# Attention run batch by batch between feed-forward chunks instead of ahead of them

**Profile.** One profiled execution on the slowest core, in us unless ns is written; L12 is line 12 of the kernel. 1 busy time (PEld: TensorE's weight loads), 2 busy tenths in 40 slices (PEclk: granted clock), 3 DMA queues, 4 the chain that ended last, 5 costly groups with the idle time before them and its releaser, 6 DMA issues.

```text
span 409.3 us, 5896 instructions
## 1 busy us (share of the span) xinstructions
PE 390.3 (95%) x2078; PEld 203.6 (50%) x2078; DVE 227.5 (56%) x436; ACT 154.9 (38%) x247; POOL 111.0 (27%) x99
## 2 busy tenths in 40 slices
PE   7879969889999999999999999999999999999995
PEld 7545545446454444455444445644444564444445
DVE  4899999995754444454444444544443364444335
ACT  3554757648753333112333311133332013333201
POOL 0526254362331253100333320033332003333200
PEclk9598989999999999999999999999999999999999
DMA  6837451415000000004000001310000121000011
GB/s 207 304 146 257 166 208 47 170 53 192 2 0 0 2 0 2 26 26 150 8 2 0 2 0 51 110 43 0 0 0 0 51 89 65 0 0 0 0 51 51
DMA packets 10638, 25.37 MB, mean 62 GB/s; under 512 B 1536, under 2 KB 3072, under 8 KB 10624
## 3 DMA queue, kind: packets, MB, share of 16 engines
q1 hardware_dynamic: 10192, 25.17, 17.4%
q10 hardware_dynamic: 432, 0.02, 0.1%
HBM read 20.99 MB, written 4.19 MB: 62 GB/s over the span
## 4 chain that ended last, share of the span: by engine, by line
PE 77%; DVE 15%; issue 3%; ACT 2%; DMA 1%; SPq 1%; DVEq 0%; ACTq 0%
PE psum L754 48%; PE psum L867 24%; DVE xn L537 2%; DVE xn_hi L543 2%; PE psum L765 2%; DVE stats L492 2%; DMA wqkv_sb<-in_wqkv 1%; DVE row_max L551 1%; DVE pt_sb L589 1%; DVE rs_u L524 1%; DVE wqkv_lo L684 1%; DVE probs L564 1%; ACT xnT L349 1%; ACT probs L372 1%; PE psum L823 1%
## 5 line engine op out<-in xcount | busy, mean ns | idle before, releaser
L331 POOL TENSOR_TENSOR hid_sb<-wqkv_sb,hid_sb 128x512 f16<-128x512 f32 x56 | 64.6, 1154 | 210.9 <-ACT hid_sb L406 210.9
L628 DVE SCALAR_TENSOR_TENSOR xn<-xn,psum 128x512 f32<-128x512 f32 x56 | 38.5, 687 | 108.8 <-ACT xn L403 108.8
L867 PE MATMUL psum<-down_w,hid_sb 128*128 128x512 f16 (+1 forms) x560 | 97.6, 336 | 0.0
L754 PE MATMUL psum<-xn_hi,gate_w 128*128 (+1 forms) x224 | 84.9, 379 | 0.0
L754 PE MATMUL psum<-xn_lo,gate_w 128*128 (+1 forms) x224 | 84.9, 379 | 0.0
L754 PE MATMUL psum<-xn_hi,up_w 128*128 (+1 forms) x224 | 84.9, 379 | 0.0
L754 PE MATMUL psum<-xn_lo,up_w 128*128 (+1 forms) x224 | 84.9, 379 | 0.0
L867 PEld LDWEIGHTS psum<-down_w,hid_sb 128*128 128x128 f16 x560 | 54.8, 98 | 43.0
L406 ACT ACTIVATE hid_sb<-wqkv_sb 128x512 f16<-128x512 f32 x56 | 35.3, 630 | 86.0 <-DVE wqkv_sb L633 86.0
L403 ACT ACTIVATE xn<-psum,tanh_scale 128x512 f32<-128x512 f32 x56 | 38.5, 687 | 43.0 <-PE psum L754 43.0
L633 DVE SCALAR_TENSOR_TENSOR wqkv_sb<-xn,hid_scale,psum 128x512 f32<-128x512 f32 x56 | 41.9, 748 | 2.0
(11 more groups left out here) (112 smaller groups left out, 413.9 us busy)
## 6 DMA issues: line engine op xcount, KB each, us to landing
x_sb<-in_x SPq DMA_DIRECT2D x32, 256.0 KB, 3.4
hid_sb<-in_gate_t SPq DMA_DIRECT2D x4, 896.0 KB, 5.4
hid_sb<-in_up_t SPq DMA_DIRECT2D x4, 896.0 KB, 6.3
hid_sb<-in_down_t SPq DMA_DIRECT2D x4, 896.0 KB, 4.7
out<-xnT SPq DMA_DIRECT2D x12, 256.0 KB, 2.0
out<-xnT SPq DMA_DIRECT2D x8, 128.0 KB, 1.7
wqkv_sb<-in_wqkv SPq DMA_DIRECT2D x2, 384.0 KB, 5.5
wo_sb<-in_wo SPq DMA_DIRECT2D x1, 256.0 KB, 5.8
```

The costliest lines, as they stand in the source:

```text
L331: nc.gpsimd.tensor_tensor(hid_lo[:, c, :], hidden[:, c % 2, :], hid_hi[:, c, :], ALU.subtract).then_inc(lo_made, 1)
L628: nc.vector.scalar_tensor_tensor(out=gate_act[:, c % 2, :], in0=gate_tanh[:, c % 2, :], scalar=1.0, in1=gate_bank(c), op0=ALU.add, op1=ALU ...
L754: last = nc.tensor.matmul(out, stationary, moving, start=(n == 0), stop=(n == len(terms) - 1))
L867: last = nc.tensor.matmul(down_bank(n, lo, hi), half[:, c, bass.ts(t, P)], down_w[:, c, lo:hi], start=(c == 0 and half is hid_hi), stop=(c ...
```

**Old kernel.**

| what | before |
| --- | --- |
| time, median of 3 runs (lowest, highest) | 410.97 us (410.63, 411.96) |
| span of the profiled execution | 409.3 us |
| TensorE (PE) busy | 390.3 us, 95% |
| VectorE (DVE) busy | 227.5 us, 56% |
| ScalarE (ACT) busy | 154.9 us, 38% |
| GpSimd (POOL) busy | 111.0 us, 27% |
| VectorE's two steps of a chunk, mean of one | 687 ns and 748 ns |
| layer norm of batch 0 (xn) made at | 12.4 us |
| last matmul ends, last VectorE step ends | 405.16 us, 407.2 us |

**Computes.**

```python
x = attn_x                               # [4, 512, 512] float32
xn = layernorm(x)                        # no affine part
# s: one head of width 128 over 512 tokens
q, k, v = split(xn @ Wqkv + bqkv)        # Wqkv [512, 384]
s = softmax(q @ k.T / sqrt(128)) @ v @ Wo + bo
# g: gated feed-forward with ternary weights, FF = 1792
gate_w = gate_t * gate_s[:, None]; up_w = up_t * up_s[:, None]; down_w = down_t * down_s[:, None]
hidden = silu(xn @ gate_w.T) * (xn @ up_w.T)
g = silu(hidden @ down_w.T)
out = x + s * g
```

**Modification.** There are now no hardware loops, and a batch is handled from start to end before the next. Batch b does 14 chunks; after chunk 4 it computes q, after 5 k, after 6 v, after 7 and 8 the scores, after 11 the transposes of the probabilities, after 13 their product with v. The projection by Wo comes between the first and second down tile, the transposes of the next batch's xn after the second. The layer norm of the next batch is computed by VectorE late in the chunks. In batch 0 the weights arrive in 11 groups: seven of two chunks' columns of gate and up, four of down, in four stage buffers, and ScalarE converts a group between chunks. The values xn_hi are rounded by ScalarE directly from PSUM, xn_lo made by VectorE from PSUM (before: a float32 copy by ScalarE, the rounding by VectorE, the difference by GpSimd); v is split in the same way. x stays in two buffers until its output is made and is read once. Only the last batch stores its last tile in halves. The warm-up is 44 matmuls instead of 28.

```diff
-    WARM_UP = 28
+    WARM_UP = 44
+    Q_SLOT, K_SLOT, V_SLOT = 4, 5, 6
+    SCORE_SLOTS = {7: (0, 1), 8: (2, 3)}
+    NORMALIZE_SLOTS = {9: (0, 1), 10: (2, 3)}
+    PT_SLOT, PV_SLOT = 11, 13
+    def pieces(b):
+        whole = [(t, 0, H) for t in range(TT)]
+        return whole if b < B - 1 else whole[:-1] + [(TT - 1, 0, H // 2), (TT - 1, H // 2, H)]
+    GROUPS = [("gu", 0), ("gu", 1), ("gu", 2), ("gu", 3), ("down", 0), ("gu", 4), ("down", 1), ("gu", 5),
+              ("down", 2), ("gu", 6), ("down", 3)]
+    CAST_SLOTS = [-1, 0, 2, 4, 5, 6, 6, 8, 9, 10, 12]
+    STAGES = 4
+    def casts_for_chunk(c):
+        return 2 * (GROUPS.index(("gu", c // 2)) + 1)
...
 # SyncE
+            def load_weights(g):
+                kind, k = GROUPS[g]
+                if g >= 2:
+                    sp.wait_ge(w_cast, 2 * (g - 1))
+                for i in range(2):
+                    s = (2 * g + i) % STAGES
+                    if kind == "gu":
+                        rows = (gate_rows, up_rows)[i][:, :, bass.ts(k, 2 * P)]
+                        dst = w_stage[:, s, :].rearrange("p (c f) -> p c f", c=HC)
+                    else:
+                        rows = down_t[k][:, bass.ts(i, FF // 2)]
+                        dst = w_stage[:, s, 0:FF // 2]
+                    sp.dma_start(dst, rows).then_inc(w_loaded[s], 16)
...
 # ScalarE
+            def take_xn_hi(b, bank):
+                for j in range(HC):
                     act.wait_ge(xt_full, b * HC + (j + 1))
+                    nc.scalar.activation(xn_hi[:, b % 2, j, :], bank(j), ACT.Copy).then_inc(xhi_made, 1)
...
+            cast_weights(0)
+            take_xn_hi(0, first_xt_bank)
+            for b in range(B):
                 for c in range(FC):
+                    gate_chunk(b, c)
+                    if b == 0:
+                        for g in range(1, len(GROUPS)):
+                            if CAST_SLOTS[g] == c:
+                                cast_weights(g)
+                        if c == 1:
+                            take_squares()
+                        if c == 3:
+                            take_wqkv_hi(0)
+                            take_wqkv_hi(1)
+                        if c == 4:
+                            take_wqkv_hi(2)
...
+                    if c in SCORE_SLOTS:
+                        exponentials(b, SCORE_SLOTS[c])
+                    if c == PT_SLOT:
+                        take_pt_hi(b)
...
 # TensorE
+            for b in range(B):
                 for c in range(FC):
+                    gate_chunk(b, c)
+                    if b == 0 and c == 2:
+                        norms()
+                    if c == Q_SLOT:
+                        project(b, 0, Q_BANK, q_full)
+                    if c == K_SLOT:
+                        project(b, 1, K_BANK, k_full)
+                    if c == V_SLOT:
+                        project_v(b)
+                    if c in SCORE_SLOTS:
+                        scores(b, SCORE_SLOTS[c])
+                    if c == PT_SLOT:
+                        transpose_probs(b)
+                    if c == PV_SLOT:
+                        probs_times_v(b)
+                down_tile(b, 0)
+                project_o(b)
+                down_tile(b, 1)
+                if b + 1 < B:
+                    transpose_next_xn(b + 1)
+                for n in range(2, len(pieces(b))):
+                    down_tile(b, n)
```

More of the change, by code:

```diff
@@ L301, in _, with take_qk_lo @@
                                     base=0, pattern=[[-1, P]], channel_multiplier=1).then_inc(identity_made, 1)
[L303 to L313, removed]
+            def take_qk_lo(b, n):
+                pool.wait_ge(qk_hi_made, b * 2 + (n + 1))
+                nc.gpsimd.tensor_tensor(qkv_lo[:, n, :], qk_f32[:, n, :], qkv_hi[:, n, :],
+                                        ALU.subtract).then_inc(qk_lo_made, 1)
@@ L323, in _, with take_hidden_lo @@
[L323 to L330, removed]
+            def take_hidden_lo(b, c):
+                pool.wait_ge(hi_made, b * FC + (c + 1))
                 nc.gpsimd.tensor_tensor(hid_lo[:, c, :], hidden[:, c % 2, :], hid_hi[:, c, :],
                                         ALU.subtract).then_inc(lo_made, 1)
[L334 to L337, removed]
@@ new lines, in cast_weights @@
+            def cast_weights(g):
+                kind, k = GROUPS[g]
+                for i in range(2):
+                    s, use = (2 * g + i) % STAGES, (2 * g + i) // STAGES
+                    act.wait_ge(w_loaded[s], 16 * (use + 1))
+                    if kind == "gu":
+                        dst = (gate_w, up_w)[i][:, :, bass.ts(k, 2 * P)]
+                        src = w_stage[:, s, :].rearrange("p (c f) -> p c f", c=HC)
+                    else:
+                        dst = down_w[:, bass.ts(i, FC // 2), bass.ts(k, H // B)]
+                        src = w_stage[:, s, 0:FF // 2].rearrange("p (c h) -> p c h", c=FC // 2)
+                    nc.scalar.activation(dst, src, ACT.Copy).then_inc(w_cast, 1)
@@ L373, in exponentials, with take_pt_hi, evacuate_o @@
                                          scale=score_scale[:], accum_out=row_sum[:, t:t + 1]).then_inc(exp_made, 1)
-            def take_pt_hi(b, chunks):
-                for j in chunks:
+            def take_pt_hi(b):
+                for j in range(TT):
                     act.wait_ge(pt_full, b * TT + (j + 1))
                     nc.scalar.activation(pt_hi[:, j, :], pt_bank(j), ACT.Copy).then_inc(pt_hi_made, 1)
-            def evacuate_o(b, bank):
+            def evacuate_o(b):
                 act.wait_ge(o_full, b + 1)
@@ L487, in _, with layernorm_stats @@
             LN_STEPS = 14
-            def layernorm_stats(b, tiles=range(TT)):
-                for t in tiles:
-                    dve.wait_ge(x_loaded[t], (b + 1) * 16)
-                    last = nc.vector.bn_stats(stats[:, t, :], x_sb[:, t, :])
-                if t == TT - 1:
-                    last.then_inc(ln_step, 1)
+            def layernorm_stats(b):
+                for t in range(TT):
+                    dve.wait_ge(x_loaded[b % 2][t], 16 * (b // 2 + 1))
+                    last = nc.vector.bn_stats(stats[:, t, :], x_sb[:, b % 2, t, :])
+                last.then_inc(ln_step, 1)
             def layernorm_variance(b):
@@ L513, in layernorm_variance, with layernorm_newton @@
                                         ALU.mult, ALU.add).then_inc(ln_step, 1)
-            def layernorm_newton(b, steps=range(3)):
-                for k in steps:
+            def layernorm_newton(b):
+                for k in range(3):
                     dve.wait_ge(ln_step, b * LN_STEPS + (5 + 3 * k))
@@ L740, in _ @@
-            finish_attn(B - 1, last_wo_bank)
-            for c in range(6, FC):
-                gate_chunk(0, c)
-            finish_group(0)
-            with dve.Fori(1, B) as i:
-                for c in range(FC):
-                    gate_chunk(i, c)
-                finish_group(i)
+            layernorm_apply(0)
+            scale_gate_up()
+            take_xn_lo(0, first_xt_bank)
+            for b in range(B):
+                for c in range(FC):
+                    gate_chunk(b, c)
+                    if b == 0:
+                        if c == 2:
+                            scale_attention_weights()
+                        if c == 3:
+                            take_wqkv_lo(0)
+                        if c == 4:
+                            take_wqkv_lo(1)
+                            dve.wait_ge(norm_step, 3)
+                            scale_scores_and_rows()
+                            take_wqkv_lo(2)
+                        if c == 5:
+                            scale_rows()
+                        if c == 6:
+                            take_wo_lo()
+                    if c == Q_SLOT:
+                        take_qk_hi(b, 0)
+                    if c == K_SLOT:
+                        take_qk_hi(b, 1)
+                    if c == V_SLOT:
+                        take_v_lo(b)
+                        if b + 1 < B:
+                            layernorm_stats(b + 1)
+                    if c in SCORE_SLOTS:
+                        t, u = SCORE_SLOTS[c]
+                        row_maximum(b, t)
+                        negate_maximum(b, t)
+                        row_maximum(b, u)
+                        negate_maximum(b, u)
+                    if c in NORMALIZE_SLOTS:
+                        t, u = NORMALIZE_SLOTS[c]
+                        invert_sum(b, t)
+                        invert_sum(b, u)
+                        normalize(b, t)
+                        normalize(b, u)
+                    if c == PT_SLOT:
+                        take_pt_lo(b)
+                    if c == PT_SLOT + 1 and b + 1 < B:
+                        layernorm_variance(b + 1)
+                    if c == PV_SLOT:
+                        split_o(b)
+                if b + 1 < B:
+                    layernorm_newton(b + 1)
+                    layernorm_apply(b + 1)
```

(178 more changed lines are left out.)

645 lines of the change are left out of this document (233 added, 412 removed).

**After the run.** Faster: a run takes 3.2% less time than it did.

The changed kernel takes 398.75 us (median of 4 runs, 397.83 to 399.16); the kernel before takes 411.39 us beside it (median of 4, 410.63 to 411.96). The ratio is 0.968, 95% interval 0.9663 to 0.9697: 12.6 us faster, 3.2%. The profiled execution has a span of 397.3 us.

A forecast was written before the change was run, and what follows sets the result against it. TensorE was taken to bound the kernel: 366.8 us of work, first chunk at 13.4 us and 4.2 us tail make 384 us; some 12 us of waits and 3 us more give span 399.5, time 401 us, range 393 to 409.

The forecast's parts named there:

- TensorE work without waits is 366.8 us: Whole kernel: four batches of 72.5 + 19.7 us on TensorE, less 2 us of first transposes, are 366.8 us.
- The later batches hide their attention; I add 3 us for them and the clock: Later batches: attention sits between chunks, where VectorE and ScalarE have room; 3 us added, also for lower clock after waits.
- ScalarE's queue makes TensorE wait 12 us in the first batch, at chunks 2, 3, 4, 10 and 12: First batch: weight conversions between chunks, 22 us, share ScalarE's queue with squares and exponentials; TensorE waits some 12 us.
- the walk: First batch: going through the slots of conversions, squares and exponentials in one ScalarE queue; some 12 us of TensorE waits.
- The first chunk starts at 13.4 us: Start of the kernel: xn is made at 12.4 us and turned, so the first chunk can start at about 13.4 us.
- The span comes to 399.5 us: Whole kernel: 384 us with no wait, some 12 us of waits and 3 us added; the time 1.7 us above the span.
- The feared way to be slower: First batch: weight transfers and ScalarE's queue hold up nearly every chunk, with low clock; 28 us, 414 us; slower 0.07.

**Why the prediction was right, and where its terms were off.**

The forecast was 401 us, range 393 to 409; 398.75 us was measured, 12.6 us under the 411.39 of the kernel before. The main cause of the gain: the attention of a batch, run by itself, was paced by VectorE's queue and left TensorE waiting; put between chunks it is hidden behind TensorE's own work. A full pass of the old attention loop took 25.76 us with VectorE busy for 24.7 of them; the same attention adds 19.2 us to a batch now (91.7 us less 72.5 for its 336 feed-forward matmuls at 3.45/16 us), which is its TensorE time. From its first transposes (12.02 us) to its last matmul (405.16 us) the old kernel spent 393.1 us on 367.0 us of TensorE work, 26 us too many. Two full passes make 13.1 of them, and they took the same time at a granted clock of 0.93 and of 1.00. About 11 lie before the first full pass (12.02 to 37.96 us, for about 15 us of TensorE work), where VectorE was busy 92% and the clock was also low, 0.75; how much each made there was not separated. About 2 lie behind the last pass. The changed kernel spends 13.6 us above its TensorE work, in its first batch, and the difference, 12.5 us, is the gain. With all attention pieces of a batch in one block after the last chunk, everything else unchanged, the kernel took 438.67 us: without the placing, the batch by batch order and the lighter steps together lose 27 us to the kernel before. The new order of the weight transfers and conversions, and reading x once, were not tried by themselves.

Point by point:

- **"TensorE work without waits is 366.8 us."** Right, 1.5 us high. The forecast left out the first batch's transposes; counted so, the trace has 365.3 us (three times 91.7 and 90.2), and 367.0 with them. The attention of a batch takes 19.2 us of TensorE, 19.7 were forecast.
- **"The later batches hide their attention; I add 3 us for them and the clock."** Right on the hiding: the second and third batch have no wait at all, with VectorE at 60%. The clock cost 1.7 us, in the first batch: chunk 3 took 5.1 us instead of 3.5, with the granted clock at 0.66 from 30 to 35 us.
- **"ScalarE's queue makes TensorE wait 12 us in the first batch, at chunks 2, 3, 4, 10 and 12."** Right in kind, somewhat high. The recorded waits there are 1.5 us (chunk 2), 1.6 (before chunk 3), 3.7 (chunk 10) and 1.9 (the probabilities, before chunk 12), 8.7 us; chunk 4 had none. From its first chunk on the first batch took 104.6 us, 12.9 more than a later one, where 15 were forecast for waits and clock. Besides the waits and the 1.7 us of the clock, 0.9 are the first chunk's matmuls, which follow ScalarE's rounding piece by piece, 0.7 the matmuls of the norms, which only this batch has, and 0.9 small pauses. With the conversions of the down weights cut to a seventh the time fell by 3 us and the last two waits to 1.8 and 0.7. What the walk missed is VectorE's part: 2.45 us of statistics for the next batch stand before its share of chunk 7, and hold up ScalarE and so the conversion behind it. They come late because VectorE's queue had first stood for 4.09 us at a half of v that ScalarE made only after four conversions.
- **"The first chunk starts at 13.4 us."** Off by 1.5 us: it starts at 14.95. The transposes begin at 12.55 us and take 1.75 us, and ScalarE's rounding comes behind them; the forecast allowed 1 us for both. The longer warm-up is not the reason: with 28 matmuls the transposes began at 11.18 us but took 3.5 us at the low clock, and the first chunk started at 14.85.
- **"The span comes to 399.5 us."** It was 397.3: 14.95 to the first chunk, 365.3 of TensorE work, 12.9 of waits, clock and the rest, and 4.2 of tail. The start came out 1.5 us later than forecast, the TensorE work 1.5 us shorter and the losses 2.1 us smaller. That the first two cancel is luck.
- **The feared way to be slower, weight transfers and the low clock holding up each chunk,** did not come. Only two chunks waited for a conversion, ScalarE waited for a transfer of weights for 0.9 us in all, before the first chunk, and where TensorE waited for a conversion at 70 us ScalarE had just been idle for VectorE.

What the forecast did not ask is why VectorE was the slower engine of the old phases. Part of it was GpSimd. Moving only GpSimd's bias additions out of the old loop took the kernel from 411.42 to 407.06 us. In each pass the four steps that make xn fell from 4.64 to 2.75 us (1.92 us with GpSimd idle), and the pass by the same 1.9 us, which makes 3.8 of the 4.4 us. A gain a third as large was thus to be had without the restructuring. The loops were not a cause: the old kernel with its loops written out took 410.24 us, a pass 25.77 us. Nor was the lighter split of xn, beyond the first chunk: with the old split put back the kernel took 402.43 us and its second and third batch the same 91.7 us. And one part of the change did not help: with 28 warm-up matmuls instead of 44 the kernel took 396.33 us (395.30 to 397.34), a ratio to the kernel before of 0.9619 instead of 0.968. In its profiled execution the low clock of chunk 3 is absent, but whether the warm-up decides that stays open: another kernel with 44 had the same start and kept the full clock there.

These parts don't add up to 12.6 us exactly, and they need not: the old split matters in one kernel and not in the other, as what VectorE or GpSimd takes counts only where TensorE waits for them.

**What to carry to other kernels.**

Where one phase is full on TensorE and another on VectorE, cutting the second into pieces and putting them between equal steps of the first is worth the difference of the two paces per pass; count the TensorE work of both together, and then walk each in-order queue in the one batch that also has the loads and conversions, for that is where the gain leaks away. Distance counts: with a chunk or two between a piece and its consumer the later batches had no wait, with none they took 8 to 10 us more each, and the kernel was slower than with separate phases. Before restructuring compare the pacing engine's steps with the same steps while the other engines idle; here a few additions moved gave 4.4 us, a third as much as the whole change.

**What the runs showed of the hardware.**

- VectorE's tensor-by-scalar steps of 128x512 float32 take 0.48 us alone and 1.2 us on average beside GpSimd's elementwise work (4.64 us for four). The Trainium skill, page "SBUF — State Buffer", section "Who interferes with whom", has VectorE and GpSimd share one pair of ports that the first to start holds for its whole instruction, for such steps among others. The traces agree in kind: moving the additions gave 1.9 us per pass. In the changed kernel the contention has moved to where nobody waits for it: the first product with the attention output in each batch, which runs beside the same additions, takes 1.67 us (192.42 us), the others 0.69.
- The clock at 30 to 35 us differed between kernels whose starts look alike. With the same two waits of about 1.5 us, before 24.4 and before 29.6 us, it was 0.66 in the changed kernel and 1.00 with 28 warm-up matmuls; and it was 1.00 with 44 of them when the attention stood in one block. Where it was low, four matmuls of 512 columns took 1.91 us instead of 1.03, and the chunk 1.7 us more. Why it falls there stays open.
- A pause of 3.9 us on TensorE, before chunk 10, was not followed by a low clock in the changed kernel (1.00 from 70 to 90 us), while with 28 warm-up matmuls a pause of 3.7 us at the same place was (0.93 from 70 to 90 us).
